# Third value chunk ahead of the first scores, and the first probability transposes inside the second query projection

## The chip, the cores and the metric

The kernel runs on 8 NeuronCores of one Trainium2 chip. Each core computes one of the eight batch elements; the weights are the same for all, and every core reads its own copy of the stream from HBM. The metric is device microseconds of the slowest core. The median of three runs before the change is 146.42 us.

## The reference, cut to what matters

A gated cross-attention block followed by a gated feed-forward block, all in float32. One core has 128 tokens of width 512, 128 context tokens, and 32 heads of width 128.

```
x = x + tanh(g_xattn) * xattn(layernorm(x), ctx, mask, bias, weights)
    # xattn: q = rmsnorm(h) @ w_q.T ; k = ctx @ w_k.T ; v = ctx @ w_v.T   (32 heads x 128)
    #        p = softmax(q k^T + position_bias, masked) ; out = h + (p v) @ w_out.T
x = x + tanh(g_ffn) * ffn(layernorm(x), W_base, b_base, W_router, A, B)
    # ffn: base linear layer plus the two best of 8 low-rank experts
```

The change lies in xattn, between the projections and the first softmax. It moves work and leaves out none of it.

## The kernel before, in words

The 32 heads are taken in G = 8 groups of GH = 4. For each group g the kernel needs four weight blocks of 1 MB (128 partitions x 4 chunks x 512 columns of float32): KEY, QUERY, VALUE and OUTPUT. SyncE streams them into a ring of eight raw buffers, in the order of use, and waits (lines 206 to 214) until the block eight places earlier has been used. The position bias of a group (256 KB) travels in the same queue.

TensorE runs one list of work written out by hand (from line 663). For group 0 it is: KEY 0, the transposes of the normalised x, the first two chunks of VALUE 0, QUERY 0, the scores of group 0, then chunks 2 and 3 of VALUE 0 (lines 666 to 676). Then, for g = 1 to 7: KEY g, the transposes of group g-1's probabilities, QUERY g, the attention products of group g-1, the first half of VALUE g, the scores of group g, the second half of VALUE g, and OUTPUT g-1.

There are two kinds of projection. `stationary` (line 576) has 32 float32 matmuls of 128x128: four chunks c, and four heads in each, with the weights as they were loaded; KEY g and QUERY 0, 1 and 7 go this way. `values`, `queries` and `output` use matmuls of 128x512 in three passes a chunk (`three_passes`, line 582): the weights are split into an upper half, which ScalarE makes (`upper`, line 307), and a lower one, which VectorE makes by a subtraction (`lower_piece`, line 410). Chunks 0 and 1 of VALUE 0 are used unsplit (line 597); chunks 2 and 3 of it are split in two pieces of 128x512, and every later split block in two pieces of 128x1024.

Around the change these are the hand-overs, each by a semaphore:

- `score_products(0)` (line 626, 8 matmul records) reads kt_sb and qt_sb, which ScalarE copies out of PSUM (line 317) once KEY 0 and QUERY 0 are done.
- VectorE adds the masked bias and takes the maxima (lines 435 and 438), ScalarE takes the exponentials (line 325), VectorE normalises p_sb (line 448, semaphore p_ok).
- `probabilities(0, 0)` waits for p_ok and transposes p_sb in four matmuls of 128x128 (line 614); ScalarE copies the result to pt_sb (line 317); `attention(0, 0)` (line 637) multiplies it with v_sb.
- ScalarE's order after the exponentials of group 0 is: copy v_sb, copy kt_sb of KEY 1, copy pt_sb, both upper pieces of VALUE 1, copy qt_sb of QUERY 1, upper half of the attention result. VectorE's after the normalisation is: both lower pieces of VALUE 1, lower half of the attention result. GpSimd adds the mask to the bias (line 267), one instruction a group.

Of the kernel before, what the change touches and what calls it, by code (L numbers as in the profile page):

```python
# [31 lines left out]
KEY, QUERY, VALUE, OUTPUT, BASE = range(5)  # L32
# [24 lines left out]
def parts(g):  # L57

    return ((0, GH),) if g < LAST else PAIRS
# [7 lines left out]
def flamingo_block(nc, x, ctx_t, mask, small, bias, w_k, w_q, w_v, w_o, w_base, w_lora, w_up, b_base, out):  # L67
    weights = {KEY: w_k, QUERY: w_q, VALUE: w_v, OUTPUT: w_o}
    stack = ExitStack()
    with stack:  # L70
# [3 lines left out]
        def sem(name):  # L74
            return stack.enter_context(nc.semaphore(name))
# [71 lines left out]
        ctx_hi_ok, ctx_lo_ok = sem("ctx_hi_ok"), sem("ctx_lo_ok")  # L147
# [27 lines left out]
        def cols(k):  # L175
            return slice(P * k, P * k + P)
# [8 lines left out]
        def wait_loaded(engine, n):  # L185

            engine.wait_ge(raw_in[n % RAW_RING], 16 * (n // RAW_RING) + 16)
# [371 lines left out]
        def _(pe):  # L559
# [4 lines left out]
            def stationary(kind, g):  # L564

                n = AT[kind, g]
                dst, tokens = (ps_q, xt) if kind == QUERY else (ps_k, ctx_raw)
                for c in range(DC):
                    if n == 0 and c == 0:
                        pe.wait_ge(first_half_in, 16)  # L570
                    if c == (DC // 2 if n == 0 else 0):
                        wait_loaded(pe, n)
                    if (kind, g) == (QUERY, 0):
                        pe.wait_ge(xt_ok[c // 2], c % 2 + 1)
                    for h in range(GH):
                        mm = pe.matmul(dst[:, cols(h)], raw[:, n % RAW_RING, c, cols(h)], tokens[:, c, :],  # L576
                                       start=c == 0 and h == 0, stop=c == DC - 1 and h == GH - 1, skip_group_check=True)
                mm.then_inc(block_used, 1)

            def three_passes(dst, left, right, first, last):  # L580
                for n, (a, b) in enumerate(((0, 0), (0, 1), (1, 0))):
                    mm = pe.matmul(dst, left[a], right[b], start=first and n == 0, stop=last and n == 2, skip_group_check=True)  # L582
                return mm

            def wait_split(n, c):
                if c % (DC // PIECES[n]) == 0:
                    pe.wait_ge(lower_ok, split_count(n, c * PIECES[n] // DC))

            def right(n, c):
                return split[:, slot(n), 0, c, :], split[:, slot(n), 1, c, :]  # L590

            def values(g, own):
                n = AT[VALUE, g]
                for c in own:
                    if (n, c * PIECES[n] // DC) in UNSPLIT:
                        wait_loaded(pe, n)
                        pe.matmul(ps_v[:, :], ctx_raw[:, c, :], raw[:, n % RAW_RING, c, :], start=c == 0, stop=False,  # L597
                                  skip_group_check=True)
                        continue
                    wait_split(n, c)  # L600
                    mm = three_passes(ps_v[:, :], (ctx_hl[:, 0, c, :], ctx_hl[:, 1, c, :]), right(n, c), c == 0, c == DC - 1)
                if c == DC - 1:
                    mm.then_inc(block_used, 1)

            def queries(g):
                n = AT[QUERY, g]
                for c in range(DC):
                    wait_split(n, c)
                    mm = three_passes(ps_q[:, :], (x_hl[:, 0, c, :], x_hl[:, 1, c, :]), right(n, c), c == 0, c == DC - 1)
                mm.then_inc(block_used, 1)  # L610

            def transposes(dst, src, done, part=(0, GH)):
                for k in range(*part):
                    last = pe.transpose(dst[:, cols(k)], src[:, cols(k)], ident[:, :])  # L614
                last.then_inc(done, 1)

            def score_products(g):
                pe.wait_ge(kt_ok, g + 1)
                if g in TURNED:
                    pe.wait_ge(qt_turned, TURNED.index(g) + 1)  # L620
                else:

                    pe.wait_ge(qt_ok, sum(k not in TURNED for k in range(g + 1)))
                for n in range(len(parts(g))):
                    for h in range(*parts(g)[n]):
                        last = pe.matmul(ps_s_of[n][:, cols(h)], qt_sb[:, cols(h)], kt_sb[:, cols(h)], start=True, stop=True)  # L626
                    last.then_inc(s_ps, 1)

            def probabilities(g, n):
                pe.wait_ge(p_ok, g + n + 1)  # L630
                transposes(ps_pt_of[n], p_sb, pt_ps, parts(g)[n])

            def attention(g, n):
                pe.wait_ge(pt_ok, g + n + 1)
                pe.wait_ge(v_ok, g + 1)
                for h in range(*parts(g)[n]):
                    last = pe.matmul(ps_at_of[n][:, cols(h)], v_sb[:, cols(h)], pt_sb[:, cols(h)], start=True, stop=True)  # L637
                last.then_inc(at_ps, 1)

            def output(g, heads):  # L640
                n = AT[OUTPUT, g]
                pe.wait_ge(at_lo_ok, g + 1)
                for h in heads:
                    wait_split(n, h)
                    mm = three_passes(ps_o[:, :], (at_hl[:, 0, cols(h)], at_hl[:, 1, cols(h)]), right(n, h),
                                      g == 0 and h == 0, False)
                if h == GH - 1:
                    mm.then_inc(block_used, 1)
# [15 lines left out]
            keep_clock(WARM_UP, ps_o, zeros)  # L664
            pe.wait_ge(ctx_in, 16)
            stationary(KEY, 0)

            pe.wait_ge(ident_ok, 1)
            pe.wait_ge(xs_ok, 1)
            for n in range(2):  # L670
                transposes(ps_xt[n], xs, xt_ps, PAIRS[n])
            values(0, (0, 1))
            stationary(QUERY, 0)
            score_products(0)
            pe.wait_ge(ctx_lo_ok, 1)
            values(0, (2, 3))
            for g in range(1, G):
                stationary(KEY, g)
                probabilities(g - 1, 0)
                if g == TURNED[0]:  # L680
                    pe.wait_ge(x_lo_ok, 1)
                if g in TURNED:
                    queries(g)
                else:
                    stationary(QUERY, g)
                attention(g - 1, 0)
                if g in TURNED:
                    pe.wait_ge(q_ok, TURNED.index(g) + 1)
                    transposes(ps_qt, q_sb, qt_ps)
                if g < LAST:  # L690
                    values(g, (0, 1))
                    score_products(g)
                    values(g, (2, 3))
                    output(g - 1, range(GH))
# [99 lines left out]
```

## Time and profile before

| what | value |
|---|---|
| median of 3 runs (lowest) | 146.42 us (146.29) |
| profiled execution, its own time | 146.39 us |
| its span, slowest core (5); fastest cores (1, 6) | 144.8 us; 143.6 us |
| TensorE matmul busy | 134.0 us, 93% of the span |
| VectorE, ScalarE, GpSimd busy | 88.0, 83.1, 15.3 us |
| share of TensorE in the chain that ended last | 89% |
| moved from HBM | 38.05 MB |

A span runs from the first to the last instruction of a core; 1.59 us of the execution's time lie around it. The chain that ended last is followed back from the last instruction, at each step to what released it. A number of microseconds from the start of the span says where something stands; "x8" counts instructions.

### The profile page before, as it was taken

Reading aid. Unit: us, or ns where it says so; the run is one execution under the profiler, and the core shown is the slowest. Engines: PE = TensorE matmul, PEld = TensorE weight load, DVE = VectorE, ACT = ScalarE, POOL = GpSimd, SP = SyncE. Lnnn points to the kernel's source line nnn. Section 1 sums busy time; section 2 is a strip of 40 time slices with the busy share of each in tenths; the row PEclk is TensorE's granted clock in tenths of the full one; section 3 lists DMA queues with packets and bytes.
Section 4 is the critical chain, followed back from the end, with each engine's and each line's share of the span. In section 5 each row is a group of like instructions: output and inputs, shape, how many; then the busy total and the mean of one; then the engine's idle time right before and its main releaser. Section 6 shows DMA issues by size and latency. Waiting matters only on the chain.

```text
span 144.8 us, 2598 instructions; the slowest of 8 cores (143.6 to 144.8 us)
## 1 busy us (share of the span) xinstructions
PE 134.0 (93%) x857; PEld 119.2 (82%) x857; DVE 88.0 (61%) x126; ACT 83.1 (57%) x163; POOL 15.3 (11%) x34
## 2 busy tenths in 40 slices
PE   5339997999999999999999999999999999999892
PEld 6239697999898889888988898889888999867781
DVE  0003383246759767767676967685769416998862
ACT  0500441678197749583968296729772766894410
POOL 2003240030110021001100130003000300000200
PEclk9955999999999999999999999999999999999999
DMA  3899999999999999999999999999999950000002
GB/s 82 101 353 349 326 326 349 326 358 346 349 340 338 346 346 362 324 362 317 319 308 317 335 341 338 344 340 342 339 355 349 336 194 0 0 0 0 5 0 72
DMA packets 7357, 38.48 MB, mean 266 GB/s; under 512 B 1072, under 2 KB 1328, under 8 KB 3248
## 3 DMA queue, kind: packets, MB, share of 16 engines
q1 hardware_dynamic: 7200, 38.18, 79.3%
q8 instruction: 7, 0.11, 0.3%
q10 hardware_dynamic: 144, 0.13, 0.3%
q14 instruction: 6, 0.05, 0.2%
HBM read 38.05 MB, written 0.26 MB: 265 GB/s over the span
## 4 chain that ended last, share of the span: by engine, by line
PE 89%; DMA 5%; DVE 1%; issue 1%; ACT 1%; SPq 0%; DVEq 0%; ACTq 0%
PE bank L582 39%; PE bank L576 29%; DMA raw<-in_w_k 5%; PE bank L614 5%; PE bank L626 5%; PE bank L637 5%; PE bank L656 1%; PE bank L597 1%; PE bank L718 1%; PE bank L659 1%; DVE y_sb L556 1%; DVE x L507 1%; PE bank L734 0%; ACT qt_sb L317 0%; PE bank L562 0%
## 5 line engine op out<-in xcount | busy, mean ns | idle before, releaser
L410 DVE TENSOR_TENSOR split<-raw,split 128x1024 fp32r<-128x1024 f32 (+1 forms) x42 | 49.2, 1208 | 10.7 <-ACT split L307 10.6
L307 ACT ACTIVATE split<-raw 128x1024 fp32r<-128x1024 f32 (+1 forms) x44 | 43.4, 1030 | 0.0
L576 PE MATMUL bank<-ctx_raw,raw 128*128 128x128 f32 x256 | 32.4, 289 | 4.6 <-DMA raw<-in_w_k 4.6
L576 PEld LDWEIGHTS bank<-ctx_raw,raw 128*128 128x128 f32 x256 | 32.2, 205 | 5.3 <-issue 4.8
L582 PE MATMUL bank<-split,ctx_hl 128*128 128x512 f32 x90 | 24.4, 407 | 0.0
L582 PE MATMUL bank<-split,at_hl 128*128 128x512 f32 x84 | 20.9, 393 | 0.0
L267 POOL TENSOR_TENSOR bm<-bias_sb,mneg 128x512 f32<-128x512 f32 x8 | 11.1, 1386 | 86.7 <-DVE nmax L438 75.2
L582 PEld LDWEIGHTS bank<-split,at_hl 128*128 128x128 f32 x84 | 15.6, 188 | 3.4
L325 ACT ACTIVATE p_sb<-p_sb,nmax 128x128 f32<-128x128 f32 x32 | 12.5, 391 | 10.1 <-DVE nmax L438 10.1
L582 PEld LDWEIGHTS bank<-split,ctx_hl 128*128 128x128 f32 x90 | 15.9, 189 | 2.8
L582 PE MATMUL bank<-split,x_hl 128*128 128x512 f32 x60 | 15.2, 403 | 0.0
L582 PEld LDWEIGHTS bank<-split,x_hl 128*128 128x128 f32 x60 | 10.9, 188 | 2.3
L576 PEld LDWEIGHTS bank<-xt,raw 128*128 128x128 f32 x96 | 11.0, 192 | 0.8 <-issue 0.8
L576 PE MATMUL bank<-xt,raw 128*128 128x128 f32 x96 | 11.3, 276 | 0.0
L317 ACT ACTIVATE v_sb<-bank 128x512 f32<-128x512 f32 x8 | 4.7, 592 | 9.2 <-PE bank L582 9.2
L626 PEld LDWEIGHTS bank<-kt_sb,qt_sb 128*128 128x128 f32 x64 | 8.2, 191 | 1.6 <-issue 1.0
L626 PE MATMUL bank<-kt_sb,qt_sb 128*128 128x128 f32 x64 | 8.6, 277 | 0.8 <-ACT qt_sb L317 0.8
L637 PEld LDWEIGHTS bank<-pt_sb,v_sb 128*128 128x128 f32 x64 | 8.2, 191 | 1.2 <-issue 0.8
L637 PE MATMUL bank<-pt_sb,v_sb 128*128 128x128 f32 x64 | 8.7, 277 | 0.4 <-ACT pt_sb L317 0.4
L445 DVE RECIPROCAL rinv<-sums 128x4 f32<-128x4 f32 (+1 forms) x9 | 1.6, 173 | 12.3 <-ACT p_sb L325 12.3
L435 DVE TENSOR_TENSOR p_sb<-bank,bm 128x512 f32<-128x512 f32 (+1 forms) x9 | 5.6, 624 | 3.7 <-PE bank L626 3.7
L317 ACT ACTIVATE kt_sb<-bank 128x512 f32<-128x512 f32 x8 | 4.7, 593 | 5.4 <-PE bank L576 5.4
(93 smaller groups left out, 111.8 us busy)
## 6 DMA issues: line engine op xcount, KB each, us to landing
raw<-in_w_v SPq DMA_DIRECT2D x8, 1024.0 KB, 19.3
raw<-in_w_q SPq DMA_DIRECT2D x8, 1024.0 KB, 17.9
raw<-in_w_o SPq DMA_DIRECT2D x8, 1024.0 KB, 19.2
raw<-in_w_k SPq DMA_DIRECT2D x7, 1024.0 KB, 16.8
bias_sb<-in_bias SPq DMA_DIRECT2D x8, 256.0 KB, 16.4
raw<-in_w_k SPq DMA_DIRECT2D x2, 512.0 KB, 8.2
raw<-in_w_base SPq DMA_DIRECT2D x1, 1024.0 KB, 15.3
lora_w<-in_w_lora SPq DMA_DIRECT2D x1, 272.0 KB, 15.3
```

Of the source, the lines that this page charges most:

```text
L267: pool.tensor_tensor(bm[:, g % 2, :, :], bias_sb[:, g % 2, :, :], spread, ALU.add).then_inc(bm_ok, 1)
L307: act.activation(part_of(n, piece, 0), raw_of(n, piece), ACT.Copy).then_inc(base_upper_ok if n == AT[BASE, 0] else upper_ok, 1)
L317: act.activation(dst, src, ACT.Copy).then_inc(done, 1)
L325: last = act.activation(p_sb[:, cols(k)], p_sb[:, cols(k)], ACT.Exp, bias=nmax[:, k:k + 1], accum_out=sums[:, k:k + 1])
L410: ve.tensor_tensor(part_of(n, piece, 1), raw_of(n, piece), part_of(n, piece, 0).bitcast(F32), ALU.subtract).then_inc(lower_ok, 1)
L435: ve.tensor_tensor(p_sb[:, own], ps_s_of[n][:, own], bm[:, g % 2, heads, :].rearrange("p h k -> p (h k)"), ALU.add).then_inc(scored, 1)
L445: ve.reciprocal(rinv[:, heads], sums[:, heads]).then_inc(inv_ok, 1)
L576: mm = pe.matmul(dst[:, cols(h)], raw[:, n % RAW_RING, c, cols(h)], tokens[:, c, :], start=c == 0 and h == 0, stop=c == DC - 1 and h == GH ...
L582: mm = pe.matmul(dst, left[a], right[b], start=first and n == 0, stop=last and n == 2, skip_group_check=True)
L614: last = pe.transpose(dst[:, cols(k)], src[:, cols(k)], ident[:, :])
L626: last = pe.matmul(ps_s_of[n][:, cols(h)], qt_sb[:, cols(h)], kt_sb[:, cols(h)], start=True, stop=True)
L637: last = pe.matmul(ps_at_of[n][:, cols(h)], v_sb[:, cols(h)], pt_sb[:, cols(h)], start=True, stop=True)
```

## The change

In group 0, TensorE takes chunk 2 of VALUE 0 before the scores of group 0 and chunk 3 after them, where it took both after them; the wait for ctx_lo_ok moves with chunk 2. The transposes of group 0's probabilities leave their place between KEY 1 and QUERY 1 and go between chunk 0 and chunk 1 of QUERY 1. Groups 1 to 7 keep their order, and no other engine's list changes.

```diff
@@ stationary
                     if (kind, g) == (QUERY, 0):
                         pe.wait_ge(xt_ok[c // 2], c % 2 + 1)
+                    if (kind, g) == (QUERY, 1) and c == 1:
+
+                        probabilities(0, 0)
                     for h in range(GH):
@@ TensorE's list
             values(0, (0, 1))
             stationary(QUERY, 0)
+
+            pe.wait_ge(ctx_lo_ok, 1)
+            values(0, (2,))
             score_products(0)
-            pe.wait_ge(ctx_lo_ok, 1)
-            values(0, (2, 3))
+            values(0, (3,))
             for g in range(1, G):
                 stationary(KEY, g)
-                probabilities(g - 1, 0)
+                if g > 1:
+                    probabilities(g - 1, 0)
```

## Rows read from the trace of the kernel before

**Rows 1.** The view of the cores: span and mean granted TensorE clock.

```profile
core 1: 143.6 us, clock 0.998
...
core 5: 144.8 us, clock 0.975
```

**Rows 2.** The page's 40 slices: TensorE's busy tenths and granted clock.

```profile
PE   5339997999999999999999999999999999999892
...
PEclk9955999999999999999999999999999999999999
```

**Rows 3.** Stretches of core 5: length, busy us of each engine, clock, DMA share, GB/s.

```profile
21.68:22.50 0.82, 0.00 (x0) 0.03 (x1) 0.00 (x0) 0.60 (x1) 0.00 (x0) 1.00 0.98 350
25.30:120.00 94.70, 94.70 (x627) 85.30 (x626) 63.21 (x74) 65.07 (x126) 9.40 (x7) 1.00 0.98 331
```

**Rows 4.** The chain that ended last, core 5: start us, us, what.

```profile
21.76 0.61 ACT qt_sb L317
22.37 0.14 issue
22.50 1.13 PE bank L626 x8
23.64 1.40 PE bank L582 x6
25.04 3.57 PE bank L576 x32
28.61 0.44 PE bank L614 x4
29.04 3.57 PE bank L576 x32
32.62 0.89 PE bank L637 x8
...
127.43 0.69 PE bank L582 x3
```

**Rows 5.** Timeline of VectorE, core 5, 17 to 33 us.

```profile
18.27 0.68 DVE L465 TENSOR_TENSOR ctx_hl<-ctx_raw,ctx_hl 128x512 fp32r<-128x512 f32 x1
...
19.37 1.88 DVE L410 TENSOR_TENSOR split<-raw,split 128x512 fp32r<-128x512 f32 x2 [0.22 <-ACT split L307]
...
27.42 0.75 DVE L448 SCALAR_TENSOR_TENSOR p_sb<-p_sb,allowed,rinv 128x512 f32<-128x512 f32 x1
30.84 2.36 DVE L410 TENSOR_TENSOR split<-raw,split 128x1024 fp32r<-128x1024 f32 x2 [2.67 <-ACT split L307]
```

**Rows 6.** Timeline of GpSimd, core 5: the first masked biases.

```profile
18.41 1.69 POOL L267 TENSOR_TENSOR bm<-bias_sb,mneg 128x512 f32<-128x512 f32 x1 [2.62 <-DMA bias_sb<-in_bias]
28.98 1.28 POOL L267 TENSOR_TENSOR bm<-bias_sb,mneg 128x512 f32<-128x512 f32 x1 [8.88 <-DMA bias_sb<-in_bias]
```

**Rows 7.** Timeline of ScalarE, core 5, 29 to 47 us.

```profile
29.20 0.59 ACT L317 ACTIVATE pt_sb<-bank 128x512 f32<-128x512 f32 x1
29.67 2.00 ACT L307 ACTIVATE split<-raw 128x1024 fp32r<-128x1024 f32 x2
32.71 0.60 ACT L317 ACTIVATE qt_sb<-bank 128x512 f32<-128x512 f32 x1 [1.04 <-PE bank L576]
...
46.84 0.60 ACT L317 ACTIVATE q_sb<-bank 128x512 f32<-128x512 f32 x1 [0.86 <-PE bank L582]
```

**Rows 8.** Timeline of SyncE's queue, core 1: the issue of VALUE 2's load.

```profile
20.64 0.33 SPq L216 DMA_DIRECT2D raw<-in_w_v  x1
```

**Rows 9.** DMA issues, core 1, 20.6 to 21 us: KB, us to landing.

```profile
raw<-in_w_v SPq DMA_DIRECT2D x1, 1024.0 KB, 20.6
```

**Rows 10.** Core 1, ScalarE: both pieces of QUERY 2, the first of VALUE 2.

```profile
40.03 2.94 ACT L307 ACTIVATE split<-raw 128x1024 fp32r<-128x1024 f32 x3
```

## Prediction

> **What bounds the kernel now.** I read the cores first: they end within 1.2 us of each other, core 5 last [rows 1]. The page's slices then show TensorE at nine tenths or more nearly everywhere after the start, and its granted clock at full speed from the fifth slice on [rows 2]. The view of stretches makes this sharp: from 25.30 to 120.00 us TensorE is busy for 94.70 of 94.70 us, while VectorE has 63.21 and ScalarE 65.07 [rows 3]. So TensorE bounds the kernel, and a microsecond counts only if it is taken off TensorE's list or out of a hole in it. The same row shows the DMA engines at 0.98: they are nearly full too, and I come back to that.
>
> The chain in order of time shows where a hole is left. QUERY 0 ends at 21.68 us; ScalarE copies its result to qt_sb from 21.76 for 0.61 us, 0.14 us of issue follow, and the scores start at 22.50 [rows 4]. In the 0.82 us between, TensorE does nothing, at a granted clock of 1.00 [rows 3]. After the scores come six value matmuls, 1.40 us, and KEY 1 starts at 25.04 [rows 4]. From there to the end of the long stretch no hole is left.
>
> **The change part by part.**
>
> *Chunk 2 of VALUE 0 into the hole.* Six matmuls take 1.40 us, so the three of one chunk take 0.70; a run of only three, near the end, is in the chain with 0.69 [rows 4]. They would run from 21.68 to 22.38. The scores don't become possible before qt_sb is there and seen, 22.50. So the chunk fits with 0.12 us to spare, the scores start at 22.50 as before, and after them only chunk 3 is left: KEY 1 starts at 22.50 + 1.13 + 0.70 = 24.33 instead of 25.04. That is a gain of 0.70 us. Bounds: no gain, if the chunk delays the scores by its own length; at the other end the scores, which take 1.13 us from a standing start while eight records in a stream (line 637) take 0.89 [rows 4], might start in a stream, 0.24 us more, 0.94 in all. I take 0.70, since qt_sb's time isn't moved by this and fixes when the scores can start.
>
> The Trainium skill has a lower price for such a matmul: "TensorE: Matmul & The Clock Gate", section "Back-to-back issue gap", gives about 131 ns sustained for 512 columns in a stream of weight load and matmul. By that the moved chunk would be worth 3 x 131 = 0.39 us, an estimate from that page. The row has 1.40 us for six, 233 ns each [rows 4], so the trace doesn't agree, and the sum goes by the row.
>
> *Are chunk 2's operands there?* Its lower half is the first of two VectorE instructions that start at 19.37 and take 1.88 us together [rows 5], so it ends near 20.3, and even both are done at 21.25, before 21.68. The lower context that the moved wait asks for is done at 18.95 [rows 5]. These two subtractions take 0.94 us each where one of the same shape took 0.68 alone [rows 5]; GpSimd's masked bias runs from 18.41 to 20.10 across them and itself takes 1.69 where the next takes 1.28 [rows 6]. They hold each other up. If the first subtraction lost a whole 1.28 us to GpSimd, it would end at 19.37 + 1.28 + 0.68 = 21.33, still in time. The Trainium skill, "SBUF — State Buffer", section "Who interferes with whom", describes exactly that: the shared ports are an exclusive lock for a whole instruction.
>
> *Transposes moved behind a quarter of QUERY 1.* They cost their 0.44 us in either place [rows 4]; what matters is when the probabilities are ready and who waits for the result. Normalised p_sb is done at 27.42 + 0.75 = 28.17 [rows 5], and this doesn't move, because the scores don't. KEY 1 now ends at 24.33 + 3.57 = 27.90. Left in their place, the transposes would wait some 0.3 us and give back nearly half the gain. Chunk 0 of QUERY 1, a quarter of 3.57 = 0.89 us [rows 4], lasts until 28.80. That covers the wait with 0.6 us to spare, so I cost the move at nothing; without that cover it is 0.3 us.
>
> Behind the transposes stand three quarters of QUERY 1 and the attention. Transposes end at 29.24, QUERY 1 at 31.92, and the attention, 0.89 us, at 32.81 [rows 4]. ScalarE copies pt_sb from about 29.35 instead of 29.20, and starts VALUE 1's upper pieces near 29.82 instead of 29.67 [rows 7]: 0.15 later, though TensorE is 0.70 earlier. They end near 31.8, when QUERY 1 is just done, so qt_sb isn't held up. VectorE's first lower piece starts 0.15 later too, at 30.99, and takes half of 2.36 [rows 5]: done at 32.17, needed at 32.81; the second is done at 33.35 and needed two chunks later. pt_sb is there near 29.9, two microseconds before the attention. Nothing is late, but the slack of the first value piece falls from about 1.5 to 0.64 us.
>
> *Loads.* No DMA is added or moved in its queue. Each load waits for a ring slot, so some are issued up to 0.70 us earlier, but engines that are 0.98 busy will not land them much earlier. I looked for the closest landing: VALUE 2 on core 1, issued at 20.64 and landed 20.6 us later, 41.24 [rows 8, 9]. ScalarE's first piece of it is the third of three instructions that start at 40.03 and take 2.94 us, so it starts near 41.99 [rows 10]; the slack is 0.75 us and falls to about 0.05. If it lands late, ScalarE has 0.86 us of idle time a little later in the group, ahead of the q_sb copy [rows 7], to take that up before TensorE feels it. So I count it as nothing, with the loss of the whole gain as the other bound if landings slip by more than about 0.9 us.
>
> *Sum.* The profiled execution took 146.39 us, 0.03 below the median of 146.42; its span is 144.8. Core 5's span becomes 144.8 - 0.70 = 144.1, and the time 146.39 - 0.70 = 145.69, rounded to 145.7. From 25 us on, TensorE's list is the same and full, so all of it should arrive at the end.
>
> **The rivals.**
>
> - *The gain is given back in groups 1 and 2.* A weight block lands too late for the earlier TensorE, or ScalarE's and VectorE's chain for VALUE 1 is the longer one. For it speaks that the DMA engines are 0.98 busy [rows 3] and that a slack shrinks to 0.05 us on one core; against it the 0.86 us behind that slack [rows 7]. If it ate everything, the time would be 146.4; half of it 146.05. It would be seen as a hole in TensorE between 31 and 50 us.
> - *The scores slip behind the new chunk: slower.* Since scores and everything after them now stand behind chunk 2's operands, a late lower half holds up the softmax of group 0. The point from which it decides: the chunk starts later than 21.68 + 0.12 + 0.70 = 22.50, 1.2 us after even the pessimistic 21.33 above. A lower half as late as 23.5 would start the scores at 24.2, 1.7 us late, less the 0.70 saved: 147.4 us. Nothing in the rows comes near.
> - *More than the chunk is gained.* The scores stream without the standing start: 0.94 us, 145.45.
> - *Nothing happens*, because qt_sb's copy doesn't bound the scores: 146.4. Against it stands the chain, which goes through that copy.
>
> **How the numbers follow.** Forecast 0.84 (145.7); given back in part or whole 0.07 (146.05 to 146.4); slower 0.02 (147.4); more gained 0.05 (145.45); nothing 0.02 (146.4). The runs before lie 0.13 us apart where undisturbed, 146.29 to 146.42, and cores differ by more than the gain in how early their first keys arrive. The range is 145.3 (146.39 less 0.94, less the runs' spread) to 146.3, which takes in half of the gain given back. All cases but a tail of the slower one lie within 2%, 2.9 us, which is about what a measurement of this kernel can tell from no change: faster 0.01, same 0.98, slower 0.01.
>
> **What would show it right or wrong.** In the trace after: three matmuls of line 582 straight after QUERY 0, scores starting within 0.15 us of where qt_sb's copy ends; KEY 1 starting 1.83 us after the scores' start instead of 2.54; four transposes in QUERY 1 after eight matmuls, with no idle time ahead of them; TensorE without a hole from there to 120 us; and spans 0.7 us shorter on every core, since each has this hole. It would be wrong if TensorE waited ahead of chunk 2, ahead of the transposes, or for VALUE 1 or VALUE 2, or if holes appeared near the end, where ScalarE and VectorE are in the chain.

## The result and the profile after

The changed kernel takes 145.88 us in the median of six runs, the kernel before 146.50 on the same occasions: a ratio of 0.9952, with a 95% interval of 0.9934 to 0.9970. That is 0.70 us less (0.0048 x 146.5), between 0.44 and 0.97. The ratio compares only runs in the fast state, and so leaves out one of the six of the kernel before, 163.85 us; without it their median is 146.42, and the difference of the medians 0.54 us instead of 0.62. The profiled execution took 146.12 us.

The cores of the change, span and mean granted clock, as in [rows 1]:

```profile
core 0: 143.9 us, clock 0.988
...
core 7: 144.6 us, clock 1.000
```

The slowest core is now core 7, and its span is only 0.2 us shorter than core 5's of before. The chain of core 7 around the change, as in [rows 4], tells why that is no measure of the change (line numbers are three higher than before: 579 is the stationary projection, 585 the three passes, 629 the scores, 617 the transposes, 640 the attention):

```profile
5.75 12.40 DMA raw<-in_w_q
18.15 0.24 issue
18.39 3.82 PE bank L579 x32
22.21 0.02 issue
22.23 0.02 ACTq L316
22.25 0.04 issue
22.30 0.61 ACT qt_sb L317
22.90 0.14 issue
23.04 1.13 PE bank L629 x8
24.17 0.71 PE bank L585 x3
24.88 4.46 PE bank L579 x40
29.34 0.44 PE bank L617 x4
29.78 2.68 PE bank L579 x24
32.46 0.89 PE bank L640 x8
```

Core 7 starts QUERY 0 at 18.39, since its weights land only at 18.15; core 5 of before started it at 17.86. From there on each step is the predicted one. The scores start 4.65 us after QUERY 0, as before (22.50 - 17.86 = 4.64). One chunk of 0.71 us stands behind them instead of 1.40, and 40 records in one piece (KEY 1 and a quarter of QUERY 1) run without a hole up to the transposes. A count such as x32 is of records: the code has four chunks of four heads, 16 float32 matmuls in a stationary projection and not 32 as said above, and each leaves two records.

TensorE's timeline on the same core shows the chunk in the hole:

```profile
18.39 3.81 PE L579 MATMUL bank<-xt,raw 128*128 128x128 f32 x32 [1.10 <-DMA raw<-in_w_q]
21.95 0.94 PE L585 MATMUL bank<-split,ctx_hl 128*128 128x512 f32 x3
23.04 1.13 PE L629 MATMUL bank<-kt_sb,qt_sb 128*128 128x128 f32 x8
23.92 0.95 PE L585 MATMUL bank<-split,ctx_hl 128*128 128x512 f32 x3
24.71 3.73 PE L579 MATMUL bank<-ctx_raw,raw 128*128 128x128 f32 x32
```

A measure free of the landing is the time from QUERY 0's start to the end of the span. Before it is 126.94 us on core 5 (144.8 - 17.86) and between 126.77 and 126.94 on all eight. After, it is 126.21 on core 7 (144.6 - 18.39) and between 126.14 and 126.33 on seven cores, with core 0 at 126.60. Core by core that is 0.60 to 0.73 us less, and 0.28 on core 0 (spans are rounded to 0.1). From QUERY 0's start to KEY 1's, in starts on the timeline, the two kernels have 24.88 - 17.86 = 7.02 and 24.71 - 18.39 = 6.32 us, 0.70 apart.

Core 0 has given more than half of its gain back. Its ScalarE:

```profile
39.87 1.99 ACT L307 ACTIVATE split<-raw 128x1024 fp32r<-128x1024 f32 x2
43.11 1.06 ACT L307 ACTIVATE split<-raw 128x1024 fp32r<-128x1024 f32 x1 [1.25 <-DMA raw<-in_w_v]
44.08 0.58 ACT L317 ACTIVATE kt_sb<-bank 128x512 f32<-128x512 f32 x1
44.55 0.59 ACT L317 ACTIVATE pt_sb<-bank 128x512 f32<-128x512 f32 x1
45.03 1.06 ACT L307 ACTIVATE split<-raw 128x1024 fp32r<-128x1024 f32 x1
45.98 0.60 ACT L317 ACTIVATE q_sb<-bank 128x512 f32<-128x512 f32 x1
```

and its TensorE:

```profile
46.72 0.63 PE L617 MATMUL bank<-ident,q_sb 128*128 128x128 f32 x4 [0.20 <-ACT q_sb L317]
```

VALUE 2 landed 21.8 us after its issue at 21.18, and ScalarE waited 1.25 us for it. Its later idle time, 0.86 us in [rows 7], was used up, and TensorE stood 0.20 us for q_sb. With that core 0 ends about 0.35 us later after QUERY 0 than the others do. On core 5 the same block was 0.62 us late for ScalarE, and TensorE had no wait.

### The profile page after: what moved, and what is told of

Its sections match the earlier page's. It is cut to its first block, busy times and chain, and to the rows that moved or that the text cites. A ratio compares the mean times of both kernels' runs of the same rounds, so it can differ in the third digit from the quotient of the medians.

```text
span 144.6 us, 2598 instructions; the slowest of 8 cores (143.1 to 144.6 us)
## 1 busy us (share of the span) xinstructions
PE 133.6 (92%) x857; PEld 118.4 (82%) x857; DVE 88.5 (61%) x126; ACT 83.2 (58%) x163; POOL 15.1 (10%) x34
## 4 chain that ended last, share of the span: by engine, by line
PE 82%; DMA 9%; SPq 3%; issue 1%; DVE 1%; ACT 1%; DVEq 0%; ACTq 0%
PE bank L585 38%; PE bank L579 25%; DMA raw<-in_w_q 9%; PE bank L629 5%; PE bank L640 5%; PE bank L617 5%; PE bank L659 1%; SPq L235 1%; PE bank L724 1%; PE bank L662 1%; DVE y_sb L556 1%; SPq L228 1%; SPq L234 1%; DVE x L507 1%; SPq L216 1%
## 5 line engine op out<-in xcount | busy, mean ns | idle before, releaser
L410 DVE TENSOR_TENSOR split<-raw,split 128x1024 fp32r<-128x1024 f32 (+1 forms) x42 | 49.7, 1221 | 10.8 <-ACT split L307 10.7
L579 PEld LDWEIGHTS bank<-ctx_raw,raw 128*128 128x128 f32 x256 | 31.3, 200 | 5.2 <-issue 4.7
L579 PE MATMUL bank<-ctx_raw,raw 128*128 128x128 f32 x256 | 31.5, 283 | 4.4 <-DMA raw<-in_w_k 4.4
L317 ACT ACTIVATE v_sb<-bank 128x512 f32<-128x512 f32 x8 | 4.7, 593 | 9.2 <-PE bank L585 9.2
L317 ACT ACTIVATE kt_sb<-bank 128x512 f32<-128x512 f32 x8 | 4.7, 593 | 4.7 <-PE bank L579 4.7
## 6 DMA issues: line engine op xcount, KB each, us to landing
raw<-in_w_q SPq DMA_DIRECT2D x8, 1024.0 KB, 18.4
bias_sb<-in_bias SPq DMA_DIRECT2D x8, 256.0 KB, 17.3
```

The source lines that it names most:

```text
L317: act.activation(dst, src, ACT.Copy).then_inc(done, 1)
L410: ve.tensor_tensor(part_of(n, piece, 1), raw_of(n, piece), part_of(n, piece, 0).bitcast(F32), ALU.subtract).then_inc(lower_ok, 1)
```

## The experiments

In the traces of the experiments, taken on other chips, TensorE's granted clock falls to 0.81 on most cores somewhere between 20 and 28 us and comes and goes after that. No trace of the kernel before was kept there, but its cores have mean granted clocks down to 0.86 and its medians are 154.6 to 159.3 us (a single run of 156.0 on one of the chips). So steps are compared between cores and stretches whose clock was still full, and whole times only with the kernel before on the same chip, where a ratio exists.

Two yardsticks on TensorE's timeline serve throughout: A, from QUERY 0's start to KEY 1's, and B, from KEY 1's start to VALUE 1's.

| kernel, core at full clock | A, us | B, us |
|---|---|---|
| before, core 5 | 24.88 - 17.86 = 7.02 | 33.27 - 24.88 = 8.39 |
| change, core 7 | 24.71 - 18.39 = 6.32 | 33.10 - 24.71 = 8.39 |
| chunk alone (e1b), core 3 | 24.04 - 17.73 = 6.31 | transposes 0.57 late |
| transposes alone (e2), core 2 | 24.05 - 17.04 = 7.01 | 32.44 - 24.05 = 8.39 |
| change without chunk 2 (e4), core 2 | 23.49 - 17.17 = 6.32 | 31.89 - 23.49 = 8.40 |
| idle subtractions ahead (e5), core 4 | 24.31 - 17.48 = 6.83 | 32.70 - 24.31 = 8.39 |
| transposes at three quarters (e7), core 5 | 23.52 - 17.21 = 6.31 | 33.48 - 23.52 = 9.96, clock falling from 30 us |
| both chunks, upper piece first (e8), core 6 | 23.23 - 17.29 = 5.94 | clock falling from 27 us |

**The chunk alone.** The change with the transposes back in their old place:

```diff
-                    if (kind, g) == (QUERY, 1) and c == 1:
-                        probabilities(0, 0)
...
-                if g > 1:
-                    probabilities(g - 1, 0)
+                probabilities(g - 1, 0)
```

> Half of the change alone: chunk 2 of VALUE 0 ahead of the scores, the transposes still between KEY 1 and QUERY 1. My theory (the chunk fills the hole, the move of the transposes covers a wait): KEY 1 starts 0.70 us earlier, so it ends before the probabilities are normalised, and TensorE stands 0.3 us ahead of the transposes; 0.35 to 0.4 us less than before, about 146.1 against 146.5, and from QUERY 0's start to the end of the span 126.5 us where before has 126.9 and the change 126.2. Rival (the move of the transposes is idle, the chunk is all): no wait ahead of the transposes, 0.70 less. Rival (the gain is the transposes'): no gain here.

On core 2 the clock stayed full until the end of KEY 1, and TensorE did wait for p_sb there, 0.41 us, and 0.25 on core 3. On the other six, whose clock had fallen by 24 us, KEY 1 took 4.26 us and there was no wait. The kernel was run again:

> The same kernel as e1_chunk_only: chunk 2 of VALUE 0 ahead of the scores, transposes in their old place. On the chip of e1_chunk_only TensorE's granted clock fell from 22 us on, so that KEY 1 took 4.26 us instead of 3.57 and outlasted the softmax: the wait I look for could not show there. At full clock my theory says: TensorE stands 0.3 us between KEY 1 and the transposes, and the gain is 0.35 to 0.4 us (146.1 where before has 146.5). Rival (the transposes' move is idle): no wait, 0.70 us.

Core 3, TensorE's timeline:

```profile
17.73 3.81 PE L576 MATMUL bank<-xt,raw 128*128 128x128 f32 x32 [0.73 <-DMA raw<-in_w_q]
21.29 0.94 PE L582 MATMUL bank<-split,ctx_hl 128*128 128x512 f32 x3
22.37 1.13 PE L626 MATMUL bank<-kt_sb,qt_sb 128*128 128x128 f32 x8
23.26 0.94 PE L582 MATMUL bank<-split,ctx_hl 128*128 128x512 f32 x3
24.04 3.73 PE L576 MATMUL bank<-ctx_raw,raw 128*128 128x128 f32 x32
28.18 0.72 PE L614 MATMUL bank<-ident,p_sb 128*128 128x128 f32 x4 [0.41 <-DVE p_sb L448]
```

and its VectorE:

```profile
27.29 0.75 DVE L448 SCALAR_TENSOR_TENSOR p_sb<-p_sb,allowed,rinv 128x512 f32<-128x512 f32 x1
```

Yardstick A is 6.31, so the chunk alone brings the 0.70. But from KEY 1's start to the transposes' start there are 28.18 - 24.04 = 4.14 us where a stream needs 3.57: 0.57 us are lost, not 0.3. p_sb is done at 28.04, and the transposes start 0.14 later. So at full clock the chunk alone would keep about 0.13 us of its 0.70, an estimate from these starts, and moving the transposes guards the other 0.57. That the second edit is idle is refuted there; at 0.81 it has nothing to guard. The medians (158.82 beside 159.34, and 158.41 beside 159.20) can't tell these sizes apart.

**The transposes alone.**

```diff
-            pe.wait_ge(ctx_lo_ok, 1)
-            values(0, (2,))
             score_products(0)
-            values(0, (3,))
+            pe.wait_ge(ctx_lo_ok, 1)
+            values(0, (2, 3))
```

> The other half alone: transposes between chunks 0 and 1 of QUERY 1, values in the order of before. My theory: they had no wait in their old place, so nothing changes, 146.5 as before; QUERY 0's start to the end of the span 126.9 us, the hole ahead of the scores 0.84 us still there. But VALUE 1's first lower piece is ready later by 0.9 us, and slack of about 1.2 us takes that. Rival (the gain is the transposes'): 0.7 us less.

Core 2 was at full clock up to 36 us:

```profile
21.68 1.13 PE L629 MATMUL bank<-kt_sb,qt_sb 128*128 128x128 f32 x8 [0.84 <-ACT qt_sb L317]
22.57 1.64 PE L585 MATMUL bank<-split,ctx_hl 128*128 128x512 f32 x6
24.05 3.73 PE L579 MATMUL bank<-ctx_raw,raw 128*128 128x128 f32 x32
27.62 1.06 PE L579 MATMUL bank<-xt,raw 128*128 128x128 f32 x8
28.51 0.60 PE L617 MATMUL bank<-ident,p_sb 128*128 128x128 f32 x4
28.95 2.84 PE L579 MATMUL bank<-xt,raw 128*128 128x128 f32 x24
31.63 1.06 PE L640 MATMUL bank<-pt_sb,v_sb 128*128 128x128 f32 x8
```

The hole of 0.84 us is back, A and B are those of before: this edit by itself moves nothing. (The median is 159.63 beside 159.34, without an interval.)

**Chunk 2 left out.** The line `values(0, (2,))` is taken out of the change; the values of group 0 then lack that chunk's part.

> The changed kernel with chunk 2 of VALUE 0 left out altogether (its three matmuls; so the values of group 0 lack a quarter of their sum). My theory (the chunk lies wholly in the hole): no faster than the change, 0.7 us less than before, 145.8; the hole of 0.84 us is back, KEY 1 starts at the same distance, 2.66 us, from QUERY 0's end. Rival (the chunk still costs part of its length, by delaying the scores): 0.1 to 0.7 us less than the change.

A is 6.32 on core 2 with three matmuls fewer, exactly that of the change, and the hole is there again: `[0.84 <-ACT qt_sb L317]` stands behind its scores. The moved chunk costs nothing where it stands. (The median is 158.72 beside 159.34, without an interval.)

**The price of a late chunk.** Four idle subtractions stand on VectorE ahead of its lower pieces of VALUE 0:

```diff
+            for n, unused in enumerate((x1, x1c, x1b, y_sb)):
+                ve.tensor_tensor(unused[:, :], x_sb[:, :], x_sb[:, :], ALU.subtract).then_inc(late, 1)
+            ve.wait_ge(late, 4)
             lower(AT[VALUE, 0])
```

> The changed kernel with four idle subtractions of 128x512 on VectorE (about 0.7 us each, on tiles used later) ahead of its lower pieces of VALUE 0. It prices the rival that ended on the slower side: chunk 2 now stands ahead of the scores and all behind them. The lower piece of chunk 2 was ready 1.3 to 2 us before it was needed; 2.7 us more make it 0.7 to 1.4 us late. My theory: TensorE stands that long ahead of chunk 2, the scores start that much later after QUERY 0, less the 0.15 us to spare, and the transposes behind them are late too; 0.7 to 1.3 us above the change. Rival (TensorE's queue takes the scores first, or the lateness is taken up later): the scores start 1.0 us after QUERY 0's end as without it.

Core 4, all at full clock:

```profile
17.48 3.81 PE L582 MATMUL bank<-xt,raw 128*128 128x128 f32 x32 [0.92 <-DMA raw<-in_w_q]
21.95 0.93 PE L588 MATMUL bank<-split,ctx_hl 128*128 128x512 f32 x3 [0.67 <-DVE split L410]
22.72 1.05 PE L632 MATMUL bank<-kt_sb,qt_sb 128*128 128x128 f32 x8
```

TensorE waits 0.67 us ahead of the chunk on this core (0.7 to 1.9 on the eight), the scores follow it in a stream, and A grows to 6.83: 0.51 of the 0.70 us are gone. On core 5, whose QUERY 0 started at 16.48, the wait is 1.75 us, A is 24.39 - 16.48 = 7.91, and the transposes wait 0.34 more. So the slower rival's mechanism is real, and at full clock it costs the wait less the 0.16 us to spare. The other six cores lost more: their clock had fallen to 0.81 by 22 to 23 us, and on cores 1, 6 and 7, after waits of 1.94, 1.88 and 1.78 us, it went on to 0.50 between 24 and 25.5 us and stayed there some 3 us, with A at 9.05 to 9.46. So the price of lateness is not one for one once the clock falls. Single runs took 158.18 us beside 156.01 for the kernel before. In the change as it is, the rival's condition isn't met on any core.

**Three quarters instead of one.** The transposes go behind chunks 0 to 2 of QUERY 1 (`c == 3`).

> The changed kernel with the transposes one step later still: behind three quarters of QUERY 1 (chunks 0 to 2) instead of one. TensorE's own list is as long. My theory (behind the transposes hang pt_sb's copy, then both upper pieces of VALUE 1 and qt_sb's copy on ScalarE, then VectorE's lower pieces): transposes end 1.8 us later, pt_sb is just in time for the attention, but VALUE 1's first lower piece comes 1.1 to 1.4 us late, and TensorE stands that long ahead of line 585: 0.5 us more than before, about 147.0. Rival (later is free as long as pt_sb is there before the attention): as the change, 145.8.

The ratio to the kernel before is 0.9992 (0.9956 to 1.0028), from 0.7 us less to 0.4 us more. That is not the 0.5 us of loss that I expected, and it doesn't show by itself that the change's gain is gone; the wait in the trace does. Core 5, ScalarE, VectorE and TensorE:

```profile
30.47 0.60 ACT L317 ACTIVATE pt_sb<-bank 128x512 f32<-128x512 f32 x1 [2.52 <-PE bank L617]
30.96 1.99 ACT L307 ACTIVATE split<-raw 128x1024 fp32r<-128x1024 f32 x2
```

```profile
32.11 2.36 DVE L410 TENSOR_TENSOR split<-raw,split 128x1024 fp32r<-128x1024 f32 x2 [4.59 <-ACT split L307]
```

```profile
33.48 1.83 PE L585 MATMUL bank<-split,ctx_hl 128*128 128x512 f32 x6 [0.83 <-DVE split L410]
```

ScalarE stands 2.52 us for the transposes while the piece of VALUE 1 queued behind that copy waits with it, and TensorE then stands 0.83 us for the lower piece. All cores but core 3 (0.79) show 0.83 or 0.84 as idle. The whole loss is larger, since the idle time is counted from the modelled end of the attention's last matmul: from the attention's start to VALUE 1's there are 33.48 - 31.32 = 2.16 us, where the same clock of 0.81 gives 0.97 without a wait. That is 1.19 us, within the 1.1 to 1.4 expected, and more than the 0.70 gained. Why the whole time shows less of it than 0.5 us stays open.

**Both chunks ahead of the scores**, and the transposes behind two quarters:

```diff
-            values(0, (2,))
+            values(0, (2, 3))
             score_products(0)
-            values(0, (3,))
```

> Both chunks 2 and 3 ahead of the scores, and the transposes behind two quarters of QUERY 1. The hole is 0.82 us, the two chunks 1.40. My theory: the scores start 0.58 us later than in before, in a stream (0.89 us instead of 1.13), so KEY 1 starts 1.0 us earlier than in before; but the softmax is 0.6 us later, pt_sb's copy later still, and VALUE 1's first lower piece comes 0.2 to 0.4 us late for TensorE: 0.7 us less than before, the same as the change. Rival (what fills the hole is all that counts): 1.0 us less, 145.5. Rival (the softmax is what counts): the scores' 0.58 us lateness shows in full, 0.1 us less than before.

> The same kernel as e3_both_chunks: chunks 2 and 3 ahead of the scores, transposes behind two quarters of QUERY 1. At full clock my theory says: scores 0.58 us later than in before, KEY 1 1.0 us earlier, VALUE 1's first lower piece 0.2 to 0.4 us late for TensorE, so 0.7 us less than before in all. Rival (only the filling of the hole counts): 1.0 us less. Rival (the softmax's time counts): 0.1 us less.

The hole is closed wholly. But from the attention's start to VALUE 1's there are 34.11 - 32.97 = 1.14 us on core 0 of the second run, where the same clock gives 0.97 without a wait: 0.17 us lost, where I expected 0.2 to 0.4, for the lower piece, which VectorE starts at 32.74, behind a pt_sb copy at 31.10. Both medians lie below those of before, 158.72 beside 159.34 and 158.41 beside 159.20, without an interval.

**ScalarE's first upper piece of VALUE 1 ahead of its copy of pt_sb**, with both chunks:

```diff
                 copy_projection(kt_sb, ps_k, KEY, g, kt_ok)
+                if g not in TURNED:
+                    upper(AT[VALUE, g], 0)
                 copy_probabilities(g - 1, 0)
...
-                    upper_block(AT[VALUE, g])
+                    upper(AT[VALUE, g], 1)
```

> e10_all without the halves of VALUE 0: both chunks ahead of the scores, transposes behind two quarters of QUERY 1, ScalarE's first upper piece of VALUE 1 ahead of its copy of pt_sb. In e9_value_halves QUERY 0 landed only 0.3 us earlier on the mean, since the two small loads moved at about 200 GB/s where the whole block moves at 370 or more. My theory: the halves are no part of e10b_all's gain, and this kernel has all of it: 6.0 us from QUERY 0's start to KEY 1's, no hole ahead of the transposes or of VALUE 1 (e3_both_chunks had 0.18 us there), 1.0 us less than before over the whole. Rival (ScalarE's order matters nothing): the 0.18 us ahead of VALUE 1 are there as in e3_both_chunks. Rival (the halves carried the gain): the time of the change, 0.7 us less than before.

The lower piece now starts at 30.25 on core 0 instead of 32.74, and VALUE 1 follows the attention after 34.10 - 33.13 = 0.97 us: the wait is gone. Core 6, at full clock until KEY 1's end:

```profile
17.29 3.81 PE L581 MATMUL bank<-xt,raw 128*128 128x128 f32 x32 [1.39 <-DMA raw<-in_w_q]
20.86 1.64 PE L587 MATMUL bank<-split,ctx_hl 128*128 128x512 f32 x6
22.34 1.05 PE L631 MATMUL bank<-kt_sb,qt_sb 128*128 128x128 f32 x8
23.23 3.74 PE L581 MATMUL bank<-ctx_raw,raw 128*128 128x128 f32 x32
```

A is 5.94, 1.08 less than before and 0.38 less than the change. The whole time doesn't bear it out: 154.15 beside 154.62, ratio 0.9981 (0.9943 to 1.0019), so at most 0.9 us less and perhaps nothing, where I expected 1.0 less. Whether the low clock or the landings took the rest was not separated. In this trace QUERY 0 started at 18.61 on core 7, which waited 1.67 us for its weights.

**VALUE 0 in two halves, QUERY 0 between them**, to bring QUERY 0's landing forward. `load_first_values`, whose lines are left out here, loads two of the block's four chunks, and TensorE's unsplit chunks wait for values_half_in:

```diff
+            load_first_values(0, values_half_in)
-            for n in (AT[VALUE, 0], AT[QUERY, 0], *range(QUARTERED, len(BLOCKS))):
+            for n in (AT[QUERY, 0], *range(QUARTERED, len(BLOCKS))):
                 load(n)
+                if n == AT[QUERY, 0]:
+                    load_first_values(1, raw_in[AT[VALUE, 0]])
```

> The changed kernel with VALUE 0 loaded in two halves of 512 KB and QUERY 0 between them, so that QUERY 0 lands half a block, 1.5 us, earlier. It tests what sets the slowest core now: in the changed kernel's trace QUERY 0 waits up to 1.1 us for its landing, on the cores that end last. If that is so, those cores gain up to 1.1 us and the time of the slowest core falls by 0.3 to 0.6 us below the change (the cores whose early clock was low then set it). Chunks 2 and 3 are split by up to 1.2 us later, near what chunk 2 can bear. Rival (the chunk becomes late): TensorE waits ahead of chunk 2 and nothing or less is gained. Rival (the late landing is made up for later): no change of the time.

QUERY 0 landed at 16.8 us on the mean of the cores, against 17.2 in the change and 17.0 before, and 17.2 and 17.3 in the two kernels with whole blocks that ran on this chip (e3b and e1b): not 1.5 us earlier. The median is 158.30 beside 159.20, without an interval. The stretch of 10 to 12 us on core 0, the change first and this kernel second (columns as in [rows 3]):

```profile
10.00:12.00 2.00, 2.00 (x11) 2.00 (x11) 0.65 (x1) 0.20 (x1) 0.00 (x0) 0.50 1.06 410
```

```profile
10.00:12.00 2.00, 2.00 (x11) 2.00 (x11) 0.88 (x2) 0.20 (x1) 0.47 (x3) 0.50 0.99 203
```

The DMA engines are as busy, but move half as much. It isn't the chip: on the eight cores this kernel has 203 to 251 GB/s in that stretch, and e1b and e3b, on the same chip, 328 to 415. The bytes saved ahead of QUERY 0 were paid for in rate.

**All together**, halves and both chunks and the upper piece first:

> Halves of VALUE 0 with QUERY 0 between them, both chunks ahead of the scores, transposes behind two quarters of QUERY 1, and ScalarE's first upper piece of VALUE 1 ahead of its copy of pt_sb. If the filled hole, the late lower piece of VALUE 1 and the late landing of QUERY 0 are three separate costs, the gains add: 1.0 us from the hole plus 0.3 to 0.6 from the landing, about 145.0 where before has 146.5. Rival: the softmax, 0.6 us later here, takes it back ahead of VALUE 1, and the time is that of the change.

> The same kernel as e10_all: VALUE 0 loaded in two halves with QUERY 0 between them, both chunks ahead of the scores, transposes behind two quarters of QUERY 1, ScalarE's first upper piece of VALUE 1 ahead of its copy of pt_sb. In e10_all's trace TensorE's clock was at 0.81 from 22 us on, with no hole between QUERY 0 and VALUE 1. At full clock my theory says: QUERY 0's start to KEY 1's start 5.85 to 5.95 us where the change has 6.32 and before 7.02; 1.0 us less than before over the whole, and 0.3 to 0.6 more from QUERY 0's earlier landing, about 145.0 where before has 146.5. Rival (the softmax, 0.6 us later, comes back as a wait ahead of the transposes or of VALUE 1): the time of the change, 145.8.

The second run gave 156.63 us beside 157.25, ratio 0.9913 (0.9867 to 0.9959), the first 158.29 beside 159.20. No hole stands between QUERY 0 and VALUE 1 on any core. But core 0 of the second run still waits 1.15 us for QUERY 0. Its A is 6.09 to 6.54 on the eight cores, with the clock fallen, so the 5.85 to 5.95 expected at full clock wasn't tested. The interval overlaps the change's own and that of the version without halves, so that this version beats the change is argued from the steps above and not shown by the whole time.

## Why the prediction was right, point by point

- *TensorE bounds the kernel, and only a hole can be filled.* Right. Between 25.30 and 119 us core 7 of the change has no idle time, and each core ends earlier after its QUERY 0. The sign that I named, spans 0.7 us shorter on every core, did not appear: cores 1, 2 and 7 have spans 0.1 to 0.3 us longer than before, since a span also holds QUERY 0's landing, which moves by more than the gain.
- *The hole holds one chunk, 0.70 us.* Right, to 0.01 us: yardstick A fell by 0.70, and leaving the chunk out changes nothing. The lower price of 131 ns a matmul, from the Trainium skill's "TensorE: Matmul & The Clock Gate", section "Back-to-back issue gap", would have made it 0.39; the traces have 0.71 us for three.
- *The chunk's operands are there in time.* Right on all cores; the late version shows what it would cost. The reading of 0.94 us for each subtraction was wrong, though: on core 5 of before the first is still running after 20.6 us, so it took about 1.3 and the second about 0.7, and it ended near 20.7 instead of 20.3, within the 21.33 that I had allowed. Core 4 of the late version shows one idle subtraction stretched from 0.69 to 1.76 us beside GpSimd's addition (18.84 to 20.39).
- *The transposes' cover is worth 0.3 us.* The mechanism was right, the term too small: 0.57 us. I set the ready time at 28.17, when the instruction ends, and left out the 0.14 us until TensorE can act on it. And I took KEY 1's end from the chain, 27.90, where on the timeline a stream's next matmul starts 0.16 us sooner (KEY 1 at 24.88 on the timeline and 25.04 in the chain): 28.17 + 0.14 - 27.74 = 0.57. With the hand-over the slack behind chunk 0 is nearer 0.5 than 0.6 us. The sum didn't hang on it, since the cover held.
- *Behind the transposes nothing is late.* Right: B is 8.39 us in both kernels. On core 7 VectorE starts VALUE 1's lower pieces at 31.52, so the first is done near 32.70. Against the attention's end in the chain, 32.46 + 0.89 = 33.35, that is the forecast slack (0.65 for 0.64); but VALUE 1 starts on the timeline at 33.10, which leaves 0.4 us, and the hand-over less. Two quarters without ScalarE's new order overran it by 0.17 us, three by 1.19.
- *The loads cost nothing.* Wrong on core 0. I found the right block, VALUE 2, and the right place for it to be absorbed, but took core 1's landing as the tightest case, though landings vary from run to run by more than 0.05 us. On core 0 the block was 1.25 us late, 0.86 was absorbed, and about 0.35 us of the gain went. That core wasn't the last, which is luck, so the time didn't show it.
- *The sum arrives at the end.* By the ratio the time fell by 0.70 us, with an interval of 0.44 to 0.97, so the agreement to the hundredth is luck. The median of 145.88 is 0.2 above the forecast of 145.7. What makes that up isn't shown; the last landing of QUERY 0 among the cores, anywhere from 17.3 to 18.4 us in these traces, moves the time by more than that. That spread was named, and not in the sum.

## What to carry to other kernels

A hole on the bounding engine is worth what fits into it, provided that what is moved was ready; and everything that hung on the end of the old order (here the softmax) now comes due earlier by the whole gain, so look for the next wait before counting it. Add the hand-over time to the moment when an instruction ends, and take both sides of a wait from the same view, or it comes out too small. When a result is turned around behind other work, ask not only who needs it but what stands behind its copy in the in-order queue of the engine that makes that copy: here the queued split, not the copy, set how far the transposes could go.

## What the runs showed of the hardware that I had not expected

- Two loads of 512 KB with one of 1 MB between them left the DMA engines 0.99 busy at 203 GB/s over 2 us, where whole blocks had 410 GB/s on the same core number in the change; cores 2 and 4 have 228 and 240 against 409 and 374, and two kernels with whole blocks on the chip of the halves had 328 to 415. Which property of the smaller loads costs that wasn't separated.
- TensorE's granted clock fell to 0.81 for most of a run on some chips, while on the chip of the result three cores of the change had a mean of 1.000 with all eight cores at work. It shifts which wait exists: at 0.81 KEY 1 takes 4.26 us and hides the softmax, at full clock it takes 3.57 and doesn't. The page of the chunk alone, first run, core 7, has it in tenths, in slices of 3.9 us (9 is 0.9 or more, 8 a slice at or mostly at 0.81):

```profile
PEclk9999988888888998888888988888889989999999
```

- The price of a hole on TensorE rises when the clock falls further: with the idle subtractions, waits of 0.67 and 1.75 us at full clock cost 0.51 and 1.59 us of A, and waits of 1.78 to 1.94 us on three cores, followed by some 3 us at 0.50, cost 2.7 to 3.1. Core 5 waited nearly as long and kept 1.00; why isn't shown.
